# A two-layer graph kernel: column passes layer by layer, or row ranges through both layers in turn

## The chip, the cores and the metric

The kernel runs on one core of a Trainium2 chip. The metric is the device time of one execution in microseconds (us); less is better. The profiled execution is one such execution, with a trace of every instruction and transfer.

## What is computed

x is 8192 x 128 and adj 8192 x 8192, all float32 (256 MB of adjacency). Cut to what matters:

```
def L0(x, adj):                                   # layer one
    m = x @ W_msg + b_msg
    logits = (m @ W_q) @ (m @ W_k).T / sqrt(128) + gate_bias
    agg = (sigmoid(logits) * adj * adj) @ m       # the "gate"
    u = relu(concat([x, agg], axis=1) @ W_upd + b_upd)
    return layernorm(u) * gamma + beta
def L1(x, adj):                                   # layer two
    a = adj + I;  d = 1 / sqrt(a.sum(-1))
    return relu(((a * d[:, None] * d[None, :]) @ x) @ W + b)     # the "hop"
x = layernorm(x + L0(x, adj))
x = layernorm(x + L1(x, adj))
```

Both layers need every element of the adjacency. Layer two needs layer one's result x1 of all rows, and the degree (row sum) of every row.

## The kernel before, in words

The adjacency is worked on in tiles of 512 rows x 256 columns, which VectorE (DVE) turns into columns on partitions (`transpose`, L904 to L908, 128 x 1024 elements). Four such tiles make a **chunk** of 512 x 1024 elements (2.1 MB), which is loaded in four pieces of 32 partitions each (`load_chunk`, L220 to L228): SyncE's (SP's) queue loads pieces 0 and 1, ScalarE's (ACT's) queue pieces 2 and 3. There are four chunk buffers (`nat`) and eight tiles (`adjT`).

```
225:            for a in (2 * who, 2 * who + 1):
226:                src = adj[bass.ds(i0, BANK), bass.ds(j0 + a * (CH // A), CH // A)]
227:                eng.dma_start(nat[ch % NAT][a * BLK:(a + 1) * BLK, :, :],
228:                              src.rearrange("(c s) w -> s c w", s=BLK)).then_inc(nat_in[ch % NAT][who], DMA)
```

**Prologue** (L713 to L734): for each of eight groups of 1024 rows, x is transposed on TensorE (PE), m, q and k are made, q and k split into a rounded part and a rest (so that three fast products stand for one of float32), and all of it is stored to HBM.

**Layer one** (L760 to L802): four ranges of 2048 rows; in each, all eight column chunks pass. A unit is one tile. In its turn PE does `logits` of the next unit (L737, six fast matmuls), ACT the sigmoid (L560) and the square of the next tile (L551), DVE the product (L1000) and the transpose eight units ahead (L906), PE `aggregate` (L746, two float32 matmuls in two passes each), GpSimd (POOL) adds the tile to the degrees (L480, two adds of 512).

**Mid**: with all ranges done, `update` (L805), relu, transposes to rows, layernorm, residual, layernorm and the scaled y follow for each group of 1024 rows, the first two groups between the layers, the others between the first hops. ACT takes square roots (L587) and scales y (L593); DVE normalises (L1038).

**Layer two** (L826 to L889): the whole adjacency is loaded and transposed a second time. A tile's hop on PE is either plain (two float32 matmuls, L833) or, for every other tile, split: ACT rounds it (L617), POOL makes the rest (L507), and PE does six fast matmuls (L842). DVE adds the identity to diagonal pieces (L935). Each finished group of 512 rows goes through W, bias, relu, residual and layernorm in the next range; the last four at the end.

Each engine runs its own list of instructions in order, and so does each queue; waits are on semaphores. The loops are loops on the chip (`Fori`).

Of the kernel before, what the change touches and what calls it, by code (L numbers as in the profile page):

```python
# [3 lines left out]

F32 = mybir.dt.float32
F32R = mybir.dt.float32r
BF16 = mybir.dt.bfloat16
# [3 lines left out]
N, D = 8192, 128  # L27
P = 128
BLK = 32
CH = 1024  # L30
BANK = 512
RANGE = 2048
NJ = N // CH
NI = N // RANGE
A = P // BLK
KT = CH // P
V = KT // 2
C = BANK // BLK
QUARTERS = RANGE // BANK
HALVES = RANGE // CH  # L40
PAIR = 2
BODIES = NJ // PAIR
CHUNKS = PAIR * QUARTERS
UNITS = CHUNKS * V
NAT = 4
ATB = 8
HT = KT // 2
PIECE = HT * P
EPS = 1e-5
DMA = 16  # L50
START = 8

MIDS = dict(norm1=1, stat2=3, norm2=6, root1=7, root2=11, keep=15,
            upd=8, relu=13, rows=12, stat1=14, beta=12)
STAGE = (5, 21)

DIAGONAL = (0, 1, 6, 7)
TAIL = NI * BODIES - BODIES
CLOSE = 3 * UNITS // 4
OPEN = UNITS // 4  # L60
LAST = dict(copy=3, z=2, stat=4, root=10, norm=8)


def build(nc, x, adj, W_msg, b_msg, W_q, W_k, gate_bias, W_upd, b_upd, ln_gamma, ln_beta, W1, b1, out):

    q_dram = nc.dram_tensor("q_split", (P, 2, N), F32, kind="Internal").ap()
    k_dram = nc.dram_tensor("k_split", (P, 2, N), F32, kind="Internal").ap()
    m_dram = nc.dram_tensor("messages", (NJ, P, CH), F32, kind="Internal").ap()
    agg_dram = nc.dram_tensor("aggregated", (P, N), F32, kind="Internal").ap()
    xT_dram = nc.dram_tensor("x_transposed", (P, N), F32, kind="Internal").ap()  # L70
    x1_dram = nc.dram_tensor("x_layer1", (2 * NJ, P, PIECE), F32, kind="Internal").ap()

    ctx = ExitStack()
    with ctx:
# [5 lines left out]

        nat = [sb(f"nat{n}", [P, C, CH // A]) for n in range(NAT)]
        adjT = [sb(f"adjT{n}", [P, CH]) for n in range(ATB)]

        q_sb = sb("q_sb", [P, 2, RANGE], F32R)
        k_sb = [sb(f"k_sb{n}", [P, 2, CH], F32R) for n in range(PAIR)]

        split_sb = sb("split_sb", [P, 2, CH], F32R)
        adj_hi = [q_sb[:, 0, n * CH:(n + 1) * CH] for n in range(2)] + [k_sb[n][:, 1, :] for n in range(2)]
        adj_lo = [q_sb[:, 1, n * CH:(n + 1) * CH] for n in range(2)] + [split_sb[:, n, :] for n in range(2)]
        y_hi, y_lo = ([k_sb[n][:, 0, part * PIECE:(part + 1) * PIECE] for n in range(PAIR)] for part in range(2))  # L90
        y_sb = [sb(f"y_sb{n}", [P, PIECE]) for n in range(PAIR)]
# [1104 lines left out]
```

## Time and profile before

| | us |
|---|---|
| median of 3 runs | 2796.86 (2795.97 to 2801.1) |
| span of the profiled execution | 2792.7 |
| PE busy | 2589.6 (93%) |
| DVE busy | 2145.9 (77%) |
| POOL busy | 1979.5 (71%) |
| ACT busy | 1469.0 (53%) |
| moved by DMA | 647.74 MB, 232 GB/s |

The span is from the first to the last instruction of the profiled execution. A row of a timeline reads: start in us, duration in us, engine, line, operation, output<-inputs, shape, how many instructions it merges, and in brackets the idle time before it with what ended it. A row of a group has busy time and mean ns of one, then idle time. In a view of stretches each engine's busy us stand with the number of instructions, then TensorE's granted clock (1.00 is 2.4 GHz), the DMA engines' busy share and GB/s. q1 is SP's queue, q10 is ACT's.

### The profile page before, as it was taken

The page shows a single profiled execution, that of the slowest core. Times are in us where ns is not written, and L with a number is a line of the kernel's source. Part 1 is how long each engine was busy: PE and PEld are TensorE (multiplying, and loading weights), DVE is VectorE, ACT ScalarE, POOL GpSimd, SP SyncE. Part 2 cuts the span into 40 slices and gives each one's busy share as a digit, 9 for nine tenths or more (in the row PEclk, how much of TensorE's full clock was granted, in tenths as well). Part 3 has the DMA queues.
Part 4 walks back from the last instruction along what each step waited for, and adds up shares of the span by engine and source line. Part 5 has one row for each costly group of instructions (what it writes and reads, how often), then busy time and mean ns, then how long its engine had stood idle before and what let it go on. Part 6 is the DMA issues. An engine that isn't in the chain of part 4 may idle for free.

```text
span 2792.7 us, 34302 instructions
## 1 busy us (share of the span) xinstructions
PE 2589.6 (93%) x8354; PEld 1550.0 (56%) x8354; DVE 2145.9 (77%) x2350; ACT 1469.0 (53%) x1523; POOL 1979.5 (71%) x1330
## 2 busy tenths in 40 slices
PE   6599999999999999999999999788898989899985
PEld 3266666666666666666666665445554555555553
DVE  3477777777777777777777777689888878888787
ACT  2266666666666666666666666333343333333331
POOL 0199888599888598886798885555676766676753
PEclk9799999999999999999999999899999999999998
DMA  7997988898989989799898897899999999999994
GB/s 257 287 200 179 222 191 196 211 208 203 211 183 213 221 197 214 177 217 210 198 221 195 194 217 166 216 265 287 279 280 295 310 301 288 276 303 304 307 293 89
DMA packets 595824, 647.74 MB, mean 232 GB/s; under 512 B 20819, under 2 KB 570454, under 8 KB 595286
## 3 DMA queue, kind: packets, MB, share of 16 engines
q1 hardware_dynamic: 321238, 374.79, 53.4%
q10 hardware_dynamic: 274560, 272.66, 40.8%
q8 instruction: 9, 0.15, 0.0%
q14 instruction: 17, 0.14, 0.0%
HBM read 611.72 MB, written 35.65 MB: 232 GB/s over the span
## 4 chain that ended last, share of the span: by engine, by line
PE 58%; POOL 18%; issue 17%; DVE 3%; ACTq 1%; SPq 1%; ACT 1%; DMA 0%; POOLq 0%; DVEq 0%
PE acc L749 31%; PE lg L741 25%; POOL q_sb L507 9%; POOL split_sb L507 8%; POOL k_sb L486 1%; ACTq L227 1%; PE acc L732 1%; PE lg L800 1%; DVE work L1000 0%; DVE adjT L906 0%; PE lg L700 0%; DVE stats L1024 0%; DMA stage_a<-in_x 0%; DVE stage_c L1038 0%; POOL work L480 0%
## 5 line engine op out<-in xcount | busy, mean ns | idle before, releaser
L480 POOL TENSOR_TENSOR work<-work,adjT 128x512 f32<-128x512 f32 x1024 | 1314.8, 1284 | 403.0 <-DVE work L1005 214.0
L906 DVE STREAM_TRANSPOSE adjT<-nat 128x1024 f32<-128x1024 f32 x1024 | 1223.0, 1222 | 156.2 <-DMA nat<-in_adj 66.4
L741 PE MATMUL lg<-q_sb,k_sb 128*128 128x512 f32 x3072 | 1001.3, 461 | 2.5 <-DVE k_sb L970 2.5
L749 PE MATMUL acc<-work 128*128 128x512 f32 x2048 | 965.2, 593 | 17.4 <-DVE work L1000 17.4
L1000 DVE TENSOR_TENSOR work<-lg,work 128x1024 f32<-128x1024 f32 x512 | 626.5, 1224 | 370.8 <-ACT lg L560 370.8
L560 ACT ACTIVATE lg<-lg,gb_col 128x1024 f32<-128x1024 f32 x512 | 557.1, 1088 | 538.6 <-PE lg L741 538.1
L741 PEld LDWEIGHTS lg<-q_sb,k_sb 128*128 128x128 f32 x3072 | 581.7, 189 | 338.5 <-issue 246.5
L749 PEld LDWEIGHTS acc<-work 128*128 128x128 f32 x2048 | 386.3, 189 | 310.9 <-issue 246.5
L551 ACT ACTIVATE work<-adjT 128x1024 f32<-128x1024 f32 x512 | 537.6, 1050 | 13.5 <-issue 13.5
L833 PE MATMUL acc<-adjT,y_sb 128*128 128x512 f32 x1024 | 497.3, 609 | 6.8 <-ACT k_sb L605 4.2
L507 POOL TENSOR_TENSOR q_sb<-adjT,q_sb 128x1024 fp32r<-128x1024 f32 x128 | 304.6, 2395 | 168.7 <-ACT q_sb L617 168.5
L507 POOL TENSOR_TENSOR split_sb<-adjT,k_sb 128x1024 fp32r<-128x1024 f32 x128 | 302.8, 2386 | 98.9 <-ACT k_sb L617 98.8
L833 PEld LDWEIGHTS acc<-adjT,y_sb 128*128 128x128 f32 x1024 | 198.6, 196 | 161.9 <-issue 136.6
L842 PE MATMUL acc<-q_sb,k_sb 128*128 128x512 f32 x768 | 246.3, 457 | 44.2 <-POOL q_sb L507 44.2
L617 ACT ACTIVATE q_sb<-adjT 128x1024 fp32r<-128x1024 f32 x128 | 134.0, 1054 | 270.5 <-DVE adjT L906 261.4
L842 PE MATMUL acc<-k_sb 128*128 128x512 f32 x512 | 228.8, 488 | 31.2 <-POOL split_sb L507 31.1
L617 ACT ACTIVATE k_sb<-adjT 128x1024 fp32r<-128x1024 f32 x128 | 135.3, 1058 | 225.8 <-DVE adjT L906 215.2
L842 PEld LDWEIGHTS acc<-q_sb,k_sb 128*128 128x128 f32 x768 | 145.4, 192 | 138.2 <-POOL q_sb L507 67.8
L842 PEld LDWEIGHTS acc<-k_sb 128*128 128x128 f32 x512 | 97.5, 190 | 92.8 <-POOL split_sb L507 49.3
L842 PE MATMUL acc<-split_sb,k_sb 128*128 128x512 f32 x256 | 101.3, 396 | 0.0
L494 POOL TENSOR_TENSOR stage_a<-stage_a,vec_all 128x1024 f32<-128x1024 f32 x8 | 18.9, 2368 | 104.3 <-DMA stage_a<-in_x 104.3
L1038 DVE TENSOR_SCALAR stage_c<-stage_b,mv,rstd 128x128 f32<-128x128 f32 x128 | 87.8, 753 | 0.9
(81 smaller groups left out, 779.7 us busy)
## 6 DMA issues: line engine op xcount, KB each, us to landing
nat<-in_adj ACTq DMA_DIRECT2D x520, 512.0 KB, 10.2
nat<-in_adj SPq DMA_DIRECT2D x504, 512.0 KB, 12.3
k_sb<-k_split SPq DMA_DIRECT2D x30, 1024.0 KB, 6.0
work<-messages SPq DMA_DIRECT2D x30, 512.0 KB, 6.9
k_split<-k_sb SPq DMA_DIRECT2D x8, 1024.0 KB, 7.4
q_split<-q_sb SPq DMA_DIRECT2D x6, 1024.0 KB, 5.1
q_sb<-q_split SPq DMA_DIRECT2D x6, 1024.0 KB, 8.0
x_transposed<-adjT SPq DMA_DIRECT2D x8, 512.0 KB, 8.2
```

Of the source, the lines that this page charges most:

```text
L480: nc.gpsimd.tensor_tensor(part, part, tile, ALU.add).then_inc(deg_added, 1)
L507: nc.gpsimd.tensor_tensor(adj_lo[u // 2 % 4], adjT[u % ATB][:, :], adj_hi[u // 2 % 4].bitcast(F32), ALU.subtract).then_inc(lo_ready, 1)
L551: nc.scalar.activation(sq[u % 2], adjT[u % ATB][:, :], ACT.Square).then_inc(sq_ready, 1)
L560: nc.scalar.activation(lg[u % 2][:, :], lg[u % 2][:, :], ACT.Sigmoid, bias=gb_col[:, :], scale=float(D) ** -0.5).then_inc(probs_ready, 1)
L617: nc.scalar.activation(adj_hi[u // 2 % 4], adjT[u % ATB][:, :], ACT.Copy).then_inc(hi_ready, 1)
L741: last = nc.tensor.matmul(lg[u % 2][:, bank(slot)], k_sb[n][:, kp, tile_at(2 * v + slot)], q_sb[:, qp, bank(quarter)], start=(kp == 0 and ...
L749: last = nc.tensor.matmul(acc[:, bank(quarter)], m_sb[n][:, tile_at(2 * v + slot)], gated[u % 2][:, bank(slot)], start=False, stop=False)
L833: last = nc.tensor.matmul(acc[:, bank(quarter)], y_sb[n][:, tile_at(v + slot)], adjT[u % ATB][:, bank(slot)], start=False, stop=False)
L842: last = nc.tensor.matmul(acc[:, bank(quarter)], y[:, tile_at(v - 1 + slot)], part[:, bank(slot)], start=False, stop=False)
L906: nc.vector.transpose(adjT[u % ATB][:, :].rearrange("p (k c s) -> p k c s", k=2, s=BLK), nat[ch % NAT][:, :, 2 * v * BLK:(2 * v + 2) * BLK ...
L1000: nc.vector.tensor_tensor(gated[u % 2], lg[u % 2][:, :], sq[u % 2], ALU.mult).then_inc(gated_ready, 1)
L1038: last = nc.vector.tensor_scalar(dst[:, tile_at(k)], src[:, tile_at(k)], mv[:, at + k, 0:1], rstd[:, at + k:at + k + 1], ALU.subtract, ALU ...
```

## The change

The kernel is written anew; the arithmetic of gate and hop stays as it was, tile by tile.

- **Order.** Eight ranges of 1024 rows go through layer one in turn, 64 gates each, all steps unrolled. The moment a range is done its mid makes y for the columns of the same number. From then on these columns are "finished": in a later range a tile of a finished column serves its gate and its hop ("fused"). Hops of earlier rows with the column finished last are loaded as tiles of their own ("hop only") and lie between later gates, from slot 6 on (a slot is four steps). What is left, 8 kept blocks and the 16 of the last column, comes in a tail of two hops a step.
- **Counts of the plan.** 512 gates, 512 hops (256 of them split), 800 tiles (512 for gates, of which 224 are fused, and 288 hop only), 128 + 72 chunks, 128 visits (four hops that sum into one bank of PSUM, then added to `sT` by DVE). Hops in ranges 0 to 7: 0, 16, 32, 48, 64, 80, 88, 88; in the tail 96. Slots without a hop: 16, 12, 8, 6, 6, 6, 4, 2.
- **Loads.** All are issued by SP, a chunk's four pieces in a row; two buffers for gate chunks (`nat_g`), two for hop chunks (`nat_h`), eight turned tiles. The buffers of hop chunks hold the prologue's and the mids' tiles at other times.
- **Mid.** Its pieces are put at fixed steps of the next range (`MID`). Normalising moves from DVE to ACT, the affine part to POOL; y's rows are added to `sT` in place of the identity to the adjacency. x1 and y go to HBM, and y of older columns is read back.
- **Prologue.** Chunk 0's stands ahead of the gates, the others' at fixed steps (`PRO`) of range 0. One product of W_q and W_k replaces two projections.

The core of the diff (the old code, which it removes, is described above):

```diff
-NAT = 4
-ATB = 8
+RING = 8
+SPLIT = 2
+SQR = 3
+LEAD = 5
+HOP_SLOT = 6
+KEPT_BACK = 8
+SPLIT_V = (1, 3)
+
+MID = dict(evac0=-3, deg=0, evac1=1, deg_rd=1, cols=0, upd=3, relu=4, beta=4, rows=5, stat1=6, root1=7, inv1=8,
+           norm1=8, affine=9, stat2=11, root2=12, inv2=13, norm2=13, y=14, yhi=15, ylo=16, x1=14, keep=17, yt=20, yadd=21)
+FIN = dict(res=-4, z=1, scale=2, bias=3, stat=4, root=5, inv=6, norm=6, out=7)
+PRO = dict(xt=0, xt_rd=1, mt=1, mt_rd=2, m=2, m_rd=3, qhi=3, qlo=4, k=4, khi=5, klo=5, keep=6)
...
+        for q in range(SLOTS):
+            col, own = (rg + q // 2) % NC, 2 * rg + q % 2
+            fused = col < rg
+            now = 0
+            if q >= HOP_SLOT and todo:
+                ahead = sum((rg + p // 2) % NC < rg for p in range(q, SLOTS))
+                now = max(0, min(len(todo), 2 - fused, -(-(len(todo) + ahead) // (SLOTS - q)) - fused))
+            units = [(b, v) for b, c in todo[:now] for v in range(V)] + [(own, v) for v in range(V) if fused]
...
+        def load_chunk(eng, hop_only, n):
+            block_, col = plan.chunks[hop_only][n]
+            nat, came = (nat_h if hop_only else nat_g)[n % 2], (h_in if hop_only else g_in)[n % 2]
+            for a in range(A):
+                src = adj[block_ * RB:(block_ + 1) * RB, col * CW + a * (CW // A):col * CW + (a + 1) * (CW // A)]
+                eng.dma_start(nat[a * BLK:(a + 1) * BLK, :, :],
+                              src.rearrange("(c s) w -> s c w", s=BLK)).then_inc(came, DMA)
...
+            for step in range(STEPS):
+                rg, at = divmod(step, RANGE)
+                for t in plan.tiles_of[step]:
+                    if t.v == V - 1 and t.chunk + 2 < len(plan.chunks[t.hop_only]):
+                        if not t.hop_only or plan.chunk_range[t.chunk + 2] == plan.chunk_range[t.chunk]:
+                            sp.wait_ge(turned, t.n + 1)
+                            load_chunk(sp, t.hop_only, t.chunk + 2)
...
+                if (c := at_mid("x1", step)) is not None:
+                    keep_x1(c)
+                if (c := at_mid("keep", step)) is not None and c < NC - 1:
+                    first = [i for i, r in enumerate(plan.chunk_range) if r == c + 1][:2]
+                    sp.wait_ge(x1_kept, DMA * (c + 1))
+                    sp.wait_ge(yhi_rd, c + 1)
+                    for i in first:
+                        load_chunk(sp, True, i)
+                    keep_y(c)
...
+            def normalise(dst, src):
+                for k in range(KT):
+                    last = nc.scalar.activation(dst[:, tile_at(k)], src[:, tile_at(k)], ACT.Identity,
+                                                bias=nmr[:, k:k + 1], scale=rstd[:, k:k + 1])
+                return last
...
+            for step in range(STEPS):
+                if step + 1 < GATES:
+                    logits(step + 1)
...
+                for t in plan.hops_of[step]:
+                    hop(t, step)
+                if step < GATES:
+                    aggregate(step)
...
+            def add_hop(w):
+                visit = visits[w]
+                dve.wait_ge(hop_done, visit.last_hop + 1)
+                to = half_of(sT[:, col_at(visit.block // 2)], visit.block % 2)
+                new = permuted(hop_ps[:, bank(w % 2)], 2)
...
+            for step in range(STEPS):
+                if step < GATES:
+                    gate(step)
+                for w in closing.get(step, ()):
+                    add_hop(w)
+                turn_to(first_tile(step + 1) + LEAD, step)
```

`keep_x1` on SP waits for the second norm of the mid and stores x1 (0.5 MB); `keep_y` waits for y's split and stores y (0.8 MB). `turn_to` issues DVE's transposes up to five tiles ahead of the next step's; a transpose waits for its chunk, and for those that used the tile's place before. From column 8 on, SP also loads k (1 MB) and messages (0.5 MB) for every eight gates.

## Rows read from the trace of the kernel before

**Rows 1.** Stretches of the span: us, then busy us and instructions of each engine.

```profile
0.00:125.50 125.50, 71.26 (x240) 37.47 (x240) 48.16 (x42) 33.17 (x31) 1.37 (x10) 0.87 0.88 279
125.50:1744.00 1618.50, 1612.11 (x5232) 978.79 (x5233) 1228.23 (x1042) 1076.35 (x1041) 1314.83 (x1024) 1.00 0.88 202
...
1774.00:2772.00 998.00, 887.78 (x2812) 523.55 (x2812) 837.55 (x1135) 349.79 (x433) 658.66 (x294) 0.96 1.08 281
```

**Rows 2.** Timeline of two gates in layer one.

```profile
999.36 1.95 PE L741 MATMUL lg<-q_sb,k_sb 128*128 128x512 f32 x6
...
1001.34 1.09 ACT L560 ACTIVATE lg<-lg,gb_col 128x1024 f32<-128x1024 f32 x1 [1.04 <-PE lg L741]
...
1002.36 1.05 ACT L551 ACTIVATE work<-adjT 128x1024 f32<-128x1024 f32 x1
...
1002.46 1.95 PE L741 MATMUL lg<-q_sb,k_sb 128*128 128x512 f32 x6
1002.53 1.23 DVE L1000 TENSOR_TENSOR work<-lg,work 128x1024 f32<-128x1024 f32 x1 [0.73 <-ACT lg L560]
...
1003.67 1.24 DVE L906 STREAM_TRANSPOSE adjT<-nat 128x1024 f32<-128x1024 f32 x1
...
1004.24 1.88 PE L749 MATMUL acc<-work 128*128 128x512 f32 x4
```

**Rows 3.** Timeline of PE, two hop pairs of layer two.

```profile
1780.16 1.88 PE L833 MATMUL acc<-adjT,y_sb 128*128 128x512 f32 x4
...
1783.26 1.88 PE L833 MATMUL acc<-adjT,y_sb 128*128 128x512 f32 x4
```

**Rows 4.** Chain of waits from 2040 to 2110 us, shares by line.

```profile
by line: issue 43.5%; POOL q_sb L507 30.0%; POOL split_sb L507 25.3%; POOL k_sb L486 3.6%; POOLq L506 0.5%; POOLq L486 0.3%; POOLq L516 0.1%
```

**Rows 5.** DMA in layer two, 2040 to 2400 us, both queues.

```profile
DMA packets 107471, 105.77 MB, mean 294 GB/s; under 512 B 3608, under 2 KB 106570, under 8 KB 107466
```

**Rows 6.** DMA from 94 to 101 us (ACT's queue), then 890 to 896 us (SP's).

```profile
DMA packets 1508, 1.50 MB, mean 214 GB/s; under 512 B 48, under 2 KB 1508, under 8 KB 1508
...
q10 hardware_dynamic: 1508, 1.50, 112.7%
...
DMA packets 1240, 1.24 MB, mean 206 GB/s; under 512 B 34, under 2 KB 1239, under 8 KB 1240
...
q1 hardware_dynamic: 1240, 1.24, 112.3%
```

**Rows 7.** DMA from 887 to 889 us, k and messages on SP's queue.

```profile
DMA packets 219, 0.83 MB, mean 416 GB/s; under 512 B 16, under 2 KB 16, under 8 KB 219
```

**Rows 8.** Timelines: prologue (25 and 26 us), degrees, an update between hops.

```profile
25.60 1.23 DVE L970 TENSOR_TENSOR k_sb<-acc,k_sb 128x1024 fp32r<-128x1024 f32 x1 [0.49 <-ACT k_sb L537]
...
26.06 1.04 PE L700 MATMUL lg<-ident,stage_a 128*128 128x128 f32 x8
...
1744.44 3.63 PE L800 MATMUL lg<-ones,work 128*128 128x1 f32 x32
...
1789.46 1.02 PE L809 MATMUL lg<-x_col,w_ut 128*128 128x512 f32 x2
...
1792.89 1.88 PE L833 MATMUL acc<-adjT,y_sb 128*128 128x512 f32 x4
```

**Rows 9.** ACT and DVE in the seam, from timelines; then groups of the page.

```profile
1769.51 2.45 ACT L593 ACTIVATE stage_b<-stage_c,dinv_now 128x128 f32<-128x128 f32 x8 [1.16 <-DVE stage_c L1038]
...
1755.89 1.68 DVE L1024 BATCH_NORM_STATS2 stats<-lg 128x6 f32<-128x128 f32 x8 [6.48 <-PE lg L700]
...
L480 POOL TENSOR_TENSOR work<-work,adjT 128x512 f32<-128x512 f32 x1024 | 1314.8, 1284 | 403.0 <-DVE work L1005 214.0
...
L507 POOL TENSOR_TENSOR q_sb<-adjT,q_sb 128x1024 fp32r<-128x1024 f32 x128 | 304.6, 2395 | 168.7 <-ACT q_sb L617 168.5
...
L560 ACT ACT_TABLE_LOAD x16 | 20.5, 1283 | 0.3
```

**Rows 10.** DVE's last instruction.

```profile
2787.22 1.11 DVE L1038 TENSOR_SCALAR stage_c<-stage_b,mv,rstd 128x128 f32<-128x128 f32 x4
```

More of the change, by code:

```diff
@@ L42 @@
-BODIES = NJ // PAIR
-CHUNKS = PAIR * QUARTERS
-UNITS = CHUNKS * V
-NAT = 4
-ATB = 8
-HT = KT // 2
-PIECE = HT * P
+NC = N // CW
+SLOTS = 2 * NC
+RANGE = SLOTS * V
+GATES = NC * RANGE
 EPS = 1e-5
 DMA = 16
[L51 to L61, printed above, removed]
+RING = 8
@@ new lines, in hops_before, with mid_ps, y_of @@
+        def hops_before(step):
+            return sum(len(h) for h in plan.hops_of[:step])
+        def mid_ps(c):
+            return lg[0] if c == NC - 1 else hop_ps
+        fused_loads = [(rg, c) for rg in range(NC) for c in range(rg - 1)]
+        late = [n for n, w in enumerate(visits) if w.first_hop >= hops_before(plan.tail) and w.col < NC - 2]
+        def y_of(t):
+            rg = t.gate // RANGE
+            if t.gate >= 0 and t.col < rg - 1:
+                return fused_loads.index((rg, t.col)) % 2
+            if t.gate < 0 and t.visit in late:
+                return (len(fused_loads) - 1) % 2
+            return len(fused_loads) % 2 if t.col == NC - 1 else 2
@@ L253, in _, with last_use @@
+        def last_use(f):
+            rg, c = fused_loads[f]
+            return max(t.hop for t in gates[rg * RANGE:(rg + 1) * RANGE] if t.col == c)
+        last_hop_chunk = [max(i for i, r in enumerate(plan.chunk_range) if r == rg) if rg in plan.chunk_range else -1
+                          for rg in range(NC)]
         @block.sync
         def _(sp):
[L255 to L263 removed]
@@ new lines, in sigmoid, with high @@
+            def sigmoid(g):
+                act.wait_ge(logits_done, g + 1)
+                nc.scalar.activation(lg[g % 2][:, :], lg[g % 2][:, :], ACT.Sigmoid, bias=gb_col[:, :],
+                                     scale=float(D) ** -0.5).then_inc(probs, 1)
+            def high(t):
+                act.wait_ge(turned, t.n + 1)
+                if t.split >= SPLIT:
+                    act.wait_ge(hop_done, splits[t.split - SPLIT].hop + 1)
+                nc.scalar.activation(adj_hi[t.split % SPLIT][:, :], adjT[t.n % RING][:, :], ACT.Copy).then_inc(hi_done, 1)
@@ L801, in _, with degrees @@
+            def degrees(c):
+                pe.wait_ge(deg_done, 2 * (c + 1) * RANGE)
+                pe.wait_ge(klo_rd, NC)
+                if c < NC - 1:
+                    pe.wait_ge(added, visits_before((c + 1) * RANGE))
+                else:
+                    pe.wait_ge(gated, GATES)
+                for k in range(KT):
+                    last = nc.tensor.matmul(mid_ps(c)[:, k:k + 1], degp[:, tile_at(k)], ones[:, :],
                                             start=True, stop=True)
@@ new lines, in _, with turn_to, first_tile @@
+            due = [0]
+            until = [t.gate for t in tiles]
+            for step in range(STEPS):
+                for t in plan.hops_of[step]:
+                    until[t.n] = step
+            def turn_to(limit, step):
+                while due[0] < min(limit, len(tiles)) and (due[0] < RING or until[due[0] - RING] <= step):
+                    turn(tiles[due[0]])
+                    due[0] += 1
+            def first_tile(step):
+                return next((t.n for s in plan.tiles_of[step:] for t in s), len(tiles))
```

1589 lines of the change are left out of this document (719 added, 870 removed).

## The prediction

> **What bounds the kernel now.** I read the stretches first. Layer one (125.5 to 1744 us) keeps PE busy 1612 of 1618.5 us at full clock; layer two (1774 to 2772 us) keeps it busy 888 of 998, with the DMA engines at a share of 1.08 and 281 GB/s; ahead of both lie 125.5 us in which PE works 71 [rows 1]. Next the timeline of layer one: a gate starts every 3.10 us (logits at 999.36 and 1002.46), and DVE's product ends 0.48 us before PE's aggregate begins (1002.53 + 1.23 against 1004.24) [rows 2]. So layer one is PE, with ACT and DVE half a microsecond behind. In layer two a pair of hop tiles, one plain and one split, costs PE 3.10 us where nothing holds it (1780.16 to 1783.26) [rows 3]; 256 pairs are 794 us of the 998. The chain there is POOL's split (55%) and "issue" (44%) [rows 4]. The view of queues then gives the number that decides: the two queues together move layer two's data at 294 GB/s [rows 5], one queue alone moves the adjacency at 206 (SP, pieces 0 and 1) or 214 (ACT in the prologue, all four pieces of a chunk in turn) [rows 6], and tiles over all 128 partitions at 416 [rows 7].
>
> **The change, part by part.**
>
> Loads. 256 chunk loads become 200 (128 for gates, 72 for hops; eight blocks keep a hop for the tail), 537 MB become 419, and 1024 transposes 800. But SP issues all of it, where ACT issued half. At 0.21 MB/us, the lone queue, a chunk of 2.1 MB takes 10.0 us; at the two queues' 0.294 it would take 7.1. I take 10.0, because ACT's stretch has the very order of pieces that SP will have. On one queue 419/0.21 = 1997 us, and 166 MB of other transfers at 0.416 some 400: 2400 us.
>
> The Trainium skill ("DMA: Bandwidth & Descriptors", section "Issuing engines are not separate DMA queues") says otherwise: who issues a DMA makes no difference but for the time of issuing it. By that rule a chunk would keep its 7.1 us, and the sum would be the first rival's.
>
> PE. 512 gates at 3.10 are 1587 us, the hops 794. A mid (degrees, update, two sets of eight transposes) costs half of L800's 3.63, 3.43 (1789.46 to 1792.89) and twice 0.9: 7.0 us. A column of the prologue costs 5.5 (transposes 1.04 and half an update, twice) [rows 8]. With eight of each PE's floor is close to 2490 us, 300 below the span: what the prologue, the seam, layer two's excess over its pairs (204) and the end cost now.
>
> Head. K of chunk 0 is split at 25.60 + 1.23 [rows 8]; logits follow: 28 us, against 125.5.
>
> Range 0: 64 x 3.10 = 198; seven columns of the prologue 38; for each, the matmul for m waits for a transpose and a copy on DVE behind the gate (2 x 1.23 less 0.48), 14 in all. 251 us. Its DMA (16 chunks, 28 MB) needs 228, beside that.
>
> Ranges 1 to 7, PE: 448 x 3.10 + 416 hops x 1.55 + 7 mids x 7.0 = 2083 us. In steps with hops the other engines keep up: POOL needs 2.6 and, for every other hop, 2.4 [rows 9], 3.8 on average, in 4.65 us. So I cost high, low and turn there at nothing; POOL has least cover, and if it lagged by a split in every pair the loss would be up to 0.3 us a step. DVE's add of a hop sum has no row; half a gate's elements give 0.6 us, a whole gate 1.23 [rows 2]. I take 0.6, under a hop step that leaves DVE about 2; without that cover 128 of them are 79 us.
>
> The mids' work on ACT and DVE falls into the first 22 steps of a range, which up to range 5 are bare gates (ACT has 0.96 us to spare in a step, DVE 0.65, and 0.48 of slack [rows 2]). Normalising goes to ACT: eight activations are 2.45 us [rows 9]; the next sigmoid is queued behind them, and they wait for DVE's inverse. Gate to gate is then 1.24 turn + some 0.6 inverse + 2.45 + 1.09 + 1.23 = 6.6 against 3.10: 3.5 us lost, twice. Each square root changes ACT's table there and back, 1.28 each [rows 9]: about 1.1 lost beyond what is to spare, twice. Moments (1.68 on DVE and their aggregates [rows 9]) lose 1.4, twice; scaling y, its split and the degrees 2. Together 14 us a mid, 98 for seven. Bounds: nothing, if PE's own 7 us of mid work cover it, and double.
>
> SP's queue. This is what I take to be dear. There are two buffers: chunk n+2 may start when the last tile of n is turned, and is wanted five steps less a turn later, 14.3 us. With 10.0 us of moving that fits, while the queue is free: eight bare gates (24.8 us) need two chunks and 1.6 MB of k and messages, 24 us. But at step 14 SP waits for x1 (the end of the second norm) with the load for steps 20 to 23 behind it. It starts 3 us after step 14 begins, follows a 0.5 MB store, and lands at about 16; DVE wants its first tile at 7.5, and holds gate 16 until it has it, since the turn stands ahead of that gate: 8 us. Then "keep" puts two hop chunks (20 us) and y (2 us) ahead of the chunk for steps 24 to 27: 20 us more. Ranges 1 to 5: 28 each, 140. In ranges 6 and 7 hops lengthen the steps to 4.65: 17 each. 174 in all. Bounds: 0, and 220 if every range lost as much as the queue is behind.
>
> Hop-dense slots need 23 of their 24.8 us on the queue: nothing lost.
>
> Tail: 96 hops need 24 chunks, two of them loaded by then: 22 x 10.0; 10 MB of columns, residual and output, 24; SP held by the last mid and PE by the last y, some 10 each. Then the last tile's chain: turn 1.24, hop 1.4, add 0.6, z 1 (as eight transposes), scale 2.45, bias 2.4 (as L507), residual 1.2, moments 2.3, root and inverse 1.2, norm 2.45, store 4.4 (DVE's last row to the span's end [rows 10]): 21. 285 us; PE alone would need 149 and 21.
>
> The sum: 28 + 251 + 2083 + 98 + 174 + 285 = 2919 us of span. The span now is 2792.7, the median of the runs shown 2796.9, 4 more: 2923; I say 2925.
>
> **The rivals.**
>
> Faster (the other side): one queue keeps the two queues' 0.294. At 7.1 us a chunk the mids' waits are 16 and 8 us (96 in all) and the tail 222: 2778, with the 4 us some 2784. Between 10.0 and 7.1 the total falls by about 48 us for each microsecond, and crosses today's time at 7.4 us, 285 GB/s. For it: SP's stretch had only pieces 0 and 1. Against it: ACT's, with all four in turn, 214 GB/s for seven microseconds [rows 6]. The rule cited above from the Trainium skill would bear this one out.
>
> Hidden: the queue is as slow, but the mids' waits do not reach PE. All of the 174 gone gives 2750, three quarters 2794. For it: each range's total on the queue is 4 to 9% below PE's. Against it: DVE's turn precedes the next gate in its queue, so a late tile stops PE, whatever the lead.
>
> Slower still: with one chunk at a time the queue stands empty between issue and first byte, and bare gates are paced by it. If 2 us go with every chunk, eight gates need 28 us for 24.8, some 30 times: 3015. It decides where a chunk takes over 12.4 us from issue to issue.
>
> Not what it says: fused tiles are loaded twice after all. 256 chunks alone would hold the queue for 2960 us, so over 3000. The plan's counts exclude it; 0.01.
>
> **How the numbers follow.** My forecast, 2925 with its own range of 2830 to 3000, has 0.62; slower still 0.13; one queue as fast 0.11, nearly all of it faster; hidden waits 0.13, of which 0.06 faster, 0.05 within 0.2% and 0.02 slower. So faster 0.16, same 0.05, slower 0.79; 0.2% (5.6 us) is about what a measurement of this kernel can tell from no change. Leaving out two in ten, the range reaches from 2775, with the fast queue inside, to 3050.
>
> **What the profile of the changed kernel would show.** The adjacency on SP's queue alone, at 205 to 217 GB/s whenever nothing else moves. In ranges 1 to 5 two holes in PE, near steps 15 and 19, with DVE's transpose idle for the load of nat_g, 8 and 20 us; between them short ones of about 3.5 us, where ACT's sigmoid stands behind a norm. Elsewhere steps of 3.10 us (bare) and 4.65 (one hop). In the tail DVE waiting for nat_h, a chunk in some 10 us, PE busy about half. First logits near 27 us.
>
> It would be wrong if one queue moved the four pieces at nearly 300 GB/s; if SP came to step 14 with the load for step 20 already landed; or if, with the queue that slow, PE's holes lay in the hop steps, which I cost at nothing.

## The result, and the profile after

The changed kernel takes 3057.23 us (median of 4 runs, 3054.42 to 3072.71) against 2796.41 us before (4 runs, 2793.14 to 2801.1): a ratio of 1.0938, with a 95% interval of 1.0908 to 1.0968. The forecast was 2925 us, with a range of 2775 to 3050 and a chance of 0.79 for slower. The side was right; the time lies 7 us above the range, and the loss is 261 us where 128 were forecast.

First the page of the profiled execution: the engines' busy time, SP's queue (packets, MB, share of 16 DMA engines' time), the chain that ended last by engine, and the groups of DVE's transposes (line, form, count | busy us, mean ns | idle before, and what ended most of it).

```profile
PE 2624.5 (86%) x8326; PEld 1582.3 (52%) x8326; DVE 1728.4 (57%) x1929; ACT 1515.2 (50%) x1729; POOL 1992.3 (65%) x1321
...
q1 hardware_dynamic: 494550, 586.62, 87.5%
...
PE 57%; DMA 15%; SPq 8%; issue 7%; ACT 6%; DVE 5%; POOL 3%; DVEq 0%; POOLq 0%; ACTq 0%
...
L881 DVE STREAM_TRANSPOSE adjT<-nat_g 128x1024 f32<-128x1024 f32 x512 | 623.5, 1225 | 353.9 <-DMA nat_g<-in_adj 218.0
...
L881 DVE STREAM_TRANSPOSE adjT<-nat_h 128x1024 f32<-128x1024 f32 x288 | 345.8, 1220 | 190.8 <-DMA nat_h<-in_adj 190.7
```

PE has 35 us more work than before (2624.5 us against 2589.6), but DVE stands 408.7 us for chunks, and SP's queue with its transfers holds 23% of the chain. The view of stretches, cut at the second gate's logits and at the last gate, answers to [rows 1]:

```profile
0.00:29.50 29.50, 16.15 (x36) 8.61 (x37) 8.69 (x8) 7.36 (x8) 7.99 (x14) 0.98 0.95 193
29.50:2701.50 2672.00, 2400.68 (x7646) 1443.14 (x7644) 1561.42 (x1617) 1403.02 (x1507) 1846.55 (x1250) 0.95 0.89 198
2701.50:3057.30 355.80, 207.65 (x649) 130.57 (x647) 158.25 (x306) 104.77 (x214) 137.74 (x59) 0.79 0.74 151
```

The head of 125.5 us has become 29.5, as forecast. PE is idle for 271 us in the ranges and for 148 in the tail, and the tail has the poorer row: its DMA engines are busy 0.74 of the time and move 151 GB/s. The tail is 96 hops, so it is not PE that makes it 356 us long.

I measured the length of each step from the start of one gate's logits to the next, and took 3.10 us and 1.55 for each hop from it; what is left is that step's loss. PE's own work for the mids is taken out of it and stands in PE's row. By part, in us:

| part | forecast | measured |
|---|---|---|
| head | 28 | 29.5 |
| range 0 | 251 | 262.2 |
| ranges 1 to 7, PE | 2083 | 2080 |
| their mids on ACT and DVE | 98 | 104 |
| chunks late at steps 16 and 20 | 174 | 189 |
| hop slots, from step 22 on | 0 | 37 |
| tail | 285 | 355.8 |
| span | 2919 | 3057.3 |

The tail is over by 71 of the 138 us that the sum lacks, the ranges by 55, range 0 by 11.

### The profile page after: what moved, and what is told of

Same layout as the page of the kernel before. It is cut to its first block, busy times and chain, and to the rows that moved or that the text cites. A ratio compares the mean times of both kernels' runs of the same rounds, so it can differ in the third digit from the quotient of the medians.

```text
span 3057.3 us, 25976 instructions
## 1 busy us (share of the span) xinstructions
PE 2624.5 (86%) x8326; PEld 1582.3 (52%) x8326; DVE 1728.4 (57%) x1929; ACT 1515.2 (50%) x1729; POOL 1992.3 (65%) x1321
## 2 busy tenths in 40 slices
DMA packets 494685, 588.27 MB, mean 192 GB/s; under 512 B 18387, under 2 KB 453334, under 8 KB 494550
## 3 DMA queue, kind: packets, MB, share of 16 engines
q1 hardware_dynamic: 494550, 586.62, 87.5%
## 4 chain that ended last, share of the span: by engine, by line
PE 57%; DMA 15%; SPq 8%; issue 7%; ACT 6%; DVE 5%; POOL 3%; DVEq 0%; POOLq 0%; ACTq 0%
PE acc L748 20%; PE lg L733 16%; PE hop_ps L773 10%; PE hop_ps L780 8%; DMA nat_h<-in_adj 7%; SPq L266 6%; DMA nat_g<-in_adj 5%; DVE adjT L881 3%; DMA nat_h<-in_x 2%; DVE sq L888 1%; ACT lg L560 1%; ACT nat_h L588 1%; DMA k_sb<-k_split 1%; POOL degp L475 1%; ACT sq L556 1%
## 5 line engine op out<-in xcount | busy, mean ns | idle before, releaser
L748 PE MATMUL acc<-sq,m_sb 128*128 128x512 f32 x2048 | 1008.6, 616 | 190.3 <-DVE sq L888 190.1
L481 POOL TENSOR_TENSOR adj_lo<-adjT,adj_hi 128x1024 fp32r<-128x1024 f32 x256 | 609.4, 2382 | 691.9 <-ACT adj_hi L567 691.6
L888 DVE TENSOR_TENSOR sq<-lg,sq 128x1024 f32<-128x1024 f32 x512 | 621.3, 1213 | 691.8 <-ACT lg L560 691.5
L881 DVE STREAM_TRANSPOSE adjT<-nat_g 128x1024 f32<-128x1024 f32 x512 | 623.5, 1225 | 353.9 <-DMA nat_g<-in_adj 218.0
L475 POOL TENSOR_TENSOR degp<-degp,adjT 128x512 f32<-128x512 f32 x496 | 635.7, 1282 | 76.7 <-DVE adjT L881 39.6
L748 PEld LDWEIGHTS acc<-sq,m_sb 128*128 128x128 f32 x2048 | 393.0, 196 | 541.8 <-issue 352.8
L477 POOL TENSOR_TENSOR degp<-degp,adjT 128x512 f32<-128x512 f32 x496 | 634.8, 1280 | 38.9
L556 ACT ACTIVATE sq<-adjT 128x1024 f32<-128x1024 f32 x512 | 537.8, 1050 | 64.3 <-DVE adjT L881 64.3
L773 PE MATMUL hop_ps<-adjT,y_f 128*128 128x512 f32 x1024 | 497.5, 610 | 17.5 <-issue 12.4
L780 PE MATMUL hop_ps<-adj_hi,y_s 128*128 128x512 f32 x1024 | 442.2, 473 | 56.7 <-POOL adj_lo L481 56.7
L881 DVE STREAM_TRANSPOSE adjT<-nat_h 128x1024 f32<-128x1024 f32 x288 | 345.8, 1220 | 190.8 <-DMA nat_h<-in_adj 190.7
## 6 DMA issues: line engine op xcount, KB each, us to landing
nat_g<-in_adj SPq DMA_DIRECT2D x512, 512.0 KB, 11.2
nat_h<-in_adj SPq DMA_DIRECT2D x288, 512.0 KB, 10.3
m_sb<-messages SPq DMA_DIRECT2D x56, 512.0 KB, 13.4
q_sb<-q_split SPq DMA_DIRECT2D x14, 512.0 KB, 11.2
```

The lines of the kernel that those rows point to most:

```text
L475: nc.gpsimd.tensor_tensor(to, to, first, ALU.add).then_inc(deg_done, 1)
L477: nc.gpsimd.tensor_tensor(to, to, second, ALU.add).then_inc(deg_done, 1)
L481: nc.gpsimd.tensor_tensor(adj_lo[t.split % SPLIT][:, :], adjT[t.n % RING][:, :], adj_hi[t.split % SPLIT][:, :].bitcast(F32), ALU.subtract) ...
L556: nc.scalar.activation(sq[g % SQR][:, :], adjT[t.n % RING][:, :], ACT.Square).then_inc(squared, 1)
L748: last = nc.tensor.matmul(acc[:, bank(h)], m_sb[j % 2][:, tile_at(2 * t.v + slot)], sq[g % SQR][:, bank(slot)], start=(at in (0, V) and sl ...
L773: last = nc.tensor.matmul(to, y_f[n][:, tile_at(t.v + slot)], adjT[t.n % RING][:, bank(slot)], start=(t.v == 0 and slot == 0), stop=False)
```

## The experiments

Numbers given as "loss at steps 16 to 21" and "from step 22 on" are sums over ranges 1 to 7, measured as above (in the changed kernel 195, of which 6 are PE's own transposes for y, and 37). The kernel before ran beside each set of four; its medians were 2797.4 to 2800.5 us.

**1. SP's order in the tail.** In the changed kernel SP issues, in turn, a chunk, the load of a residual tile (L386), a chunk, the store of a result (L392). Here is a part of its queue in the tail of the changed kernel:

```profile
2873.63 0.34 SPq L386 DMA_DIRECT2D nat_g<-x_layer  x1
2874.02 2.26 SPq L266 DMA_DIRECT2D nat_h<-in_adj  x4
2892.46 1.85 SPq L392 DMA_DIRECT2D out<-nat_g  x4
2894.36 2.12 SPq L266 DMA_DIRECT2D nat_h<-in_adj  x4
2909.25 0.34 SPq L386 DMA_DIRECT2D nat_g<-x_layer  x1
```

From 2838 us on a chunk goes out every 15 to 20 us, and always right behind a residual or a result. The view of SP's waits in that stretch (line waited for: us in total, times, longest) says what it stands for:

```profile
SPq L392 <- ACT nat_g L588: 113.9, 8, 17.1
SPq L386 <- DVE nat_g L970: 85.2, 6, 22.2
```

```diff
-FIN = dict(res=-4, z=1, scale=2, bias=3, stat=4, root=5, inv=6, norm=6, out=7)
+FIN = dict(res=0, z=1, scale=2, bias=3, stat=4, root=5, inv=6, norm=6, out=11)
```

> In the tail alone, the load of the residual tile (res -4 to 0) and the store of the result (out 7 to 11) stand later in SyncE's order, where what they wait for is done before SyncE comes to them. Theory (SyncE's waits for these two hold back the chunk behind them, so that one chunk at a time is in flight): the tail of 356 us shrinks by 55 to 75 us, the time to 2980 to 3005 us, and the waits before lines 386 and 392 in the tail, 85 and 114 us, go to nearly nothing. Rival (the tail is paced by what one queue can carry, and the waits only fill time that it has anyway): 3045 to 3060 us, with the waits moved to line 266.

Measured: 2993.78 us (2988.47 to 3002.16), ratio to before 1.070 (1.068 to 1.072), 63 us less than the changed kernel. The tail is 292.3 us; the ranges are unchanged. The same two waits, and the stretch of the tail:

```profile
SPq L392 <- ACT nat_g L588: 36.6, 4, 16.9
...
SPq L386 <- DVE nat_g L970: 9.6, 1, 9.6
```

```profile
2694.00:2986.30 292.30, 196.07 (x649) 121.96 (x647) 168.13 (x306) 104.75 (x214) 137.95 (x59) 0.87 0.90 184
```

The theory holds, though a part of the waits stays: same bytes, same queue, and the DMA share rises from 0.74 to 0.90. Where SP waits for ACT's third norm, the next chunk waits too, though its buffer is free.

**2. x1 one step later.** The store of x1 stands behind the load for step 20 in place of ahead of it.

```diff
-norm2=13, y=14, yhi=15, ylo=16, x1=14, keep=17, yt=20, yadd=21
+norm2=13, y=14, yhi=15, ylo=16, x1=15, keep=17, yt=20, yadd=21
```

> Only the store of the normalised rows (x1) moves one step later in SyncE's order, behind the load of the chunk for step 20. Theory (that chunk is late because SyncE waits for the second normalisation ahead of it): the hole of 6 to 7 us at step 16 goes in every range after the first, 3010 to 3030 us. Rival (the queue has to carry the same bytes between steps 10 and 24, so the hole moves to step 20): the hole at 16 goes, the one at 20 grows by as much, and the time stays within 12 us of 3057.

Measured: 3033.48 us (3026.44 to 3037.24), ratio 1.0836 (1.0818 to 1.0854), 24 us less. The hole at step 16 is gone in every range; the one at step 20 grew from 17.2 to 21.6 us in range 1 and from 19.1 to 22.8 in range 2. The loss at steps 16 to 21 fell from 195 to 166. The time lies 3 us above the theory's range. Both were partly right: the wait is the cause of the first hole, and about a third of what it cost comes back at the second.

**3. "Keep" behind the next gate chunk.** This is what SP's queue does near step 20 of range 2 in the changed kernel:

```profile
628.30 0.34 SPq L374 DMA_DIRECT2D x_layer<-nat_h  x1
628.69 2.63 SPq L266 DMA_DIRECT2D nat_g<-in_adj  x4
635.61 13.24 SPq L266 DMA_DIRECT2D nat_h<-in_adj  x8
648.90 2.38 SPq L378 DMA_DIRECT2D y_whole<-y_f  x1
651.32 0.56 SPq L379 DMA_DIRECT2D y_split<-y_s  x1
651.92 9.51 SPq L266 DMA_DIRECT2D nat_g<-in_adj  x4
```

And these are DVE's transposes in the same stretch that had to wait:

```profile
641.52 1.25 DVE L881 STREAM_TRANSPOSE adjT<-nat_g 128x1024 f32<-128x1024 f32 x1 [6.67 <-DMA nat_g<-in_adj]
...
674.29 1.25 DVE L881 STREAM_TRANSPOSE adjT<-nat_g 128x1024 f32<-128x1024 f32 x1 [18.82 <-DMA nat_g<-in_adj]
```

The gate chunk goes out right behind x1, and lands 12.8 us later, 6.67 too late; the next is issued from 651.92 on, behind eight pieces for hops and two stores, and is 18.82 us late. Here the whole "keep" goes behind it.

```diff
-x1=14, keep=17, yt=20, yadd=21
+x1=14, keep=19, yt=20, yadd=21
```

> Only the place in SyncE's order where the first two hop chunks and y are moved (the wait for the high half of y, eight pieces, the wait for the low half, two stores) goes from step 17 to step 19, which puts it behind the load of the gate chunk for step 24. Theory (that chunk is late because SyncE stands at the waits for y ahead of it, not because the queue is too slow): the hole of 17 to 27 us at step 20 falls below 9 us in ranges 1 to 7, and the time by 50 to 110 us to 2945 to 3005 us, some of it coming back at steps 24 to 31 where the hop chunks now stand behind. Rival (the queue is the limit): the hole only moves to steps 24 to 31 and the time stays within 20 us of 3057.

Measured: 3006.62 us (2994.97 to 3013.47), ratio 1.073 (1.069 to 1.077), 51 us less. The hole at step 20 is down to 0.9 us in ranges 1 to 5, and to 10 and 8 in the last two; the loss at steps 16 to 21 fell from 195 to 77, but that from step 22 on rose from 37 to 111. DVE's and PE's waits in the ranges, the changed kernel first, then this one:

```profile
DVE adjT L881 <- DMA nat_g<-in_adj: 218.0, 25, 22.8
DVE adjT L881 <- DMA nat_h<-in_adj: 30.9, 7, 10.9
...
PE lg L733 <- DMA k_sb<-k_split: 11.8, 3, 7.6
```

```profile
DVE adjT L881 <- DMA nat_g<-in_adj: 85.7, 23, 6.8
DVE adjT L881 <- DMA nat_h<-in_adj: 66.1, 15, 12.9
...
PE lg L733 <- DMA k_sb<-k_split: 55.5, 9, 13.3
```

So most of the wait for gate chunks goes, and over half of what went turns up as waits for hop chunks and k. The gain is at the lower edge of the theory's, the time 2 us above its range; the queue has too much to carry in these steps, whatever comes first.

**4. All three moves in SP's order.** The edits of 1, 2 and 3 together, with the one queue.

> The same three moves in SyncE's order (res 0, out 11, x1 15, keep 19), but with the one queue of the changed kernel. Theory (order is the larger part, the second queue the smaller): 2860 to 2930 us, within 70 us of the version with two queues. Rival (with the waits gone, the one queue's rate sets the mids): 2950 us and more, with holes of over 10 us at steps 24 to 31.

Measured: 2885.23 us (2881.08 to 2891.71), ratio 1.0315 (1.028 to 1.0349), 172 us less than the changed kernel: more than the three alone (63 + 24 + 51 = 138). The loss at steps 16 to 21 is 25 us, that from step 22 on 107, and the tail 280.2 us. The holes at steps 22 and 23, about 11 us in range 1, are of the kind the rival foresaw, two steps earlier; the total is still the theory's.

**5. A second queue.** Half of each chunk's pieces go to ACT's queue, as before the change, in the order of the changed kernel; the first two gate chunks and the first two hop chunks of each range stay whole on SP's (`turned_at` is the step in which DVE turns a tile; ACT waits one step later).

```diff
-                            load_chunk(sp, t.hop_only, t.chunk + 2)
+                        load_chunk(sp, t.hop_only, t.chunk + 2, (0, 1))
...
+                for t in turned_at.get(step - 1, ()):
+                    if follows(t):
+                        act.wait_ge(turned, t.n + 1)
+                        load_chunk(act, t.hop_only, t.chunk + 2, (2, 3))
```

> Pieces 2 and 3 of every chunk but the first of each stream are issued on ScalarE's queue, one step after VectorE has turned the tile that frees the buffer; all else as in the changed kernel. Theory (one queue carries some 0.2 MB per us, two some 0.29, and this is the cause of the holes at steps 16 and 20 of each layer-one end): a chunk lands in 7 to 8 us instead of 10 to 11, the holes at step 20 (17 to 27 us in ranges 1 to 7) shrink to below 8 us each, those at step 16 to below 3, and the tail by some 40 us: 2790 to 2880 us. Rival (the 16 engines are shared by both queues, so a second queue saves only issue time): chunks still land in 10 us or more and the time stays within 25 us of 3057.

Measured: 2963.86 us (2958.79 to 2965.49), ratio 1.0579 (1.0561 to 1.0596), 93 us less. The tail is 302.4 us and the loss from step 22 on 10, but the hole at step 20 is longer than with one queue. At the same place as above, range 2:

```profile
664.70 1.25 DVE L898 STREAM_TRANSPOSE adjT<-nat_g 128x1024 f32<-128x1024 f32 x1 [24.39 <-DMA nat_g<-in_adj]
```

Neither expectation holds. The hole at step 16, the hop slots and the tail gain. That can be the second queue's rate, or that ACT's halves of the chunks no longer stand behind SP's waits for x1, residuals and results; experiment 9 tells the two apart. It does nothing for step 20: SP's half of the gate chunk still stands behind eight pieces and y.

**6. Pieces over all partitions, on one queue.** Sixteen pieces of 128 KB, the arithmetic unchanged.

```diff
-            for a in range(A):
-                src = adj[block_ * RB:(block_ + 1) * RB, col * CW + a * (CW // A):col * CW + (a + 1) * (CW // A)]
-                eng.dma_start(nat[a * BLK:(a + 1) * BLK, :, :],
-                              src.rearrange("(c s) w -> s c w", s=BLK)).then_inc(came, DMA)
+            for c in range(C):
+                src = adj[block_ * RB + c * BLK:block_ * RB + (c + 1) * BLK, col * CW:(col + 1) * CW]
+                eng.dma_start(nat[:, c, :], src.rearrange("s (a w) -> a s w", a=A)).then_inc(came, DMA)
```

> One queue as in the changed kernel, but a chunk is loaded by 16 pieces of 32 rows, each over all 128 partitions, in place of 4 pieces of 32 partitions. Theory (the queue itself, or its 1 KB rows, set the pace): chunks land in 10 to 12 us as now, time 3040 to 3090 us. Rival (a piece over 32 partitions reaches only a part of the way into the memory, so one queue loses by their shape): chunks land in 6 to 8 us, as the tiles over 128 partitions did at 416 GB/s, and the time falls to 2800 to 2900 us.

Measured: 5129.6 us (5126.37 to 5130.28), ratio 1.8313 (1.8283 to 1.8344). Both theories missed, since issuing took over. SP's queue, and the queue's row of the page:

```profile
1998.75 9.48 SPq L266 DMA_DIRECT2D nat_g<-in_adj  x7
```

```profile
q1 hardware_dynamic: 494550, 586.62, 34.0%
```

Seven issues took 9.48 us, 1.35 each. There are 3200 of them; at 1.35 us that is an estimate of 4320 of the span's 5127.5 us, so SP is the bound. What the run does show is the time of a packet: 34.0% of 16 engines' 5127.5 us over 494550 packets is 56 ns, where the changed kernel's row gives 87 ns (87.5% of 16 x 3057.3 us). The engines were little used here, so this alone does not settle the shape.

**7. Four wide pieces.** Same count, same 512 KB, same rows of 1 KB as in the changed kernel, but each piece goes to all 128 partitions. In this experiment and in 8 and 10 the blocks of a chunk land in other places, and these kernels leave out putting them right: they do the same amount of work, but on a rearranged adjacency.

```diff
-                eng.dma_start(nat[a * BLK:(a + 1) * BLK, :, :],
-                              src.rearrange("(c s) w -> s c w", s=BLK)).then_inc(came, DMA)
+                eng.dma_start(nat[:, 4 * a:4 * a + 4, :],
+                              src.rearrange("(c s) w -> s c w", s=P)).then_inc(came, DMA)
```

> One queue, four pieces of 512 KB and rows of 1 KB to a chunk as in the changed kernel, but piece a brings 128 rows each to four slots over all 128 partitions in place of 512 rows to 32 partitions; the blocks so land in other places, and gates and hops are computed on a rearranged adjacency. Theory (a packet is slow because all 16 engines write to the same 32 partitions at a time): the median 1 KB packet takes 46 to 60 ns in place of 85, a chunk lands in 6 to 8 us, and the time falls by 60 to 130 us. Rival (one queue carries no more than 0.21 MB per us whatever it writes to): packets of 75 ns and more, landing in 10 to 11 us, time within 20 us of 3057.

Measured: 2841.84 us (2839.47 to 2846.44), ratio 1.0159 (1.0128 to 1.0191), 215 us less, with one queue and SP's order as it was; the theory had 60 to 130. A chunk's pieces land in 7.3 us (gates) and 6.4 (hops), against 11.2 and 10.3. The loss at steps 16 to 21 falls from 195 to 91, that from step 22 on from 37 to 3, the tail to 298.8 us. Here is the queue while it carries nothing but the adjacency, 637 to 648 us in the changed kernel, then 340 to 346 us in this one:

```profile
DMA packets 2351, 2.33 MB, mean 211 GB/s; under 512 B 80, under 2 KB 2351, under 8 KB 2351
```

```profile
DMA packets 2030, 2.02 MB, mean 336 GB/s; under 512 B 62, under 2 KB 2030, under 8 KB 2030
```

One queue, the same rows: 336 GB/s in place of 211, more than both queues of the kernel before (294 GB/s as a mean of 360 us, [rows 5]). The slowness is in what a piece writes to, not in the queue.

**8. Half the partitions.** Each piece goes to 64 partitions, two pieces to the lower half and two to the upper.

```diff
-                eng.dma_start(nat[a * BLK:(a + 1) * BLK, :, :],
-                              src.rearrange("(c s) w -> s c w", s=BLK)).then_inc(came, DMA)
+                eng.dma_start(nat[a // 2 * 64:a // 2 * 64 + 64, 8 * (a % 2):8 * (a % 2) + 8, :],
+                              src.rearrange("(c s) w -> s c w", s=64)).then_inc(came, DMA)
```

> As the run with spread pieces, but each piece of 512 KB goes to 64 partitions, two pieces to the lower and two to the upper half (again a rearranged adjacency). Theory (what counts is whether the packets in flight go to both halves of the partitions): the 1 KB packet stays at 75 to 90 ns and the time within 40 us of 3057. Rival (what counts is how many partitions share the packets, 32, 64 or 128): packets of 50 to 65 ns, time 2850 to 2950 us.

Measured: 3081.42 us (3070.06 to 3087.84), ratio 1.0998 (1.0967 to 1.1028). From 638 to 649 us, the adjacency alone:

```profile
DMA packets 2364, 2.34 MB, mean 213 GB/s; under 512 B 79, under 2 KB 2364, under 8 KB 2364
```

So 64 partitions of one half are no better than 32 (213 GB/s against 211), and 128 are (336). The Trainium skill states this ("SBUF — State Buffer", section "Door 1: The DMA port swizzle (why `[64,N]` ≈ `[32,N]`)"): the partitions of one half reach half of the memory's ports, and 32 of them as many as 64. The three rows agree with it.

**9. Two queues in the same half.** As experiment 5, but SP issues pieces 0 and 2, ACT 1 and 3, so that both queues start in the lower half.

```diff
-                        load_chunk(sp, t.hop_only, t.chunk + 2, (0, 1))
+                        load_chunk(sp, t.hop_only, t.chunk + 2, (0, 2))
...
-                        load_chunk(act, t.hop_only, t.chunk + 2, (2, 3))
+                        load_chunk(act, t.hop_only, t.chunk + 2, (1, 3))
```

> As the version with two queues, but SyncE issues pieces 0 and 2 of a chunk and ScalarE pieces 1 and 3, so that both queues write to the lower half of the partitions first and to the upper half next. Theory of the halves: the gain of the second queue is lost, 1 KB packets of 80 to 90 ns, 3000 to 3060 us. Rival (two groups of 32 partitions at a time are enough): packets of about 70 ns and 2950 to 2980 us, as with pieces 0, 1 and 2, 3.

Measured: 2991.79 us (2990.87 to 2995.11), ratio 1.0694 (1.0671 to 1.0716), 28 us more than with pieces 0, 1 and 2, 3, and 65 less than the changed kernel. From 1338 to 1348 us both queues carry the adjacency alone, in experiment 5, then here:

```profile
DMA packets 3409, 3.38 MB, mean 338 GB/s; under 512 B 105, under 2 KB 3409, under 8 KB 3409
```

```profile
DMA packets 2251, 2.25 MB, mean 225 GB/s; under 512 B 69, under 2 KB 2250, under 8 KB 2250
```

By rate the theory of the halves holds: two queues that start in the same half move 225 GB/s, little more than one queue (211), and with a half each 338. By time the result lies between the two theories, and the tail says why; again experiment 5, then here:

```profile
2659.60:2962.00 302.40, 203.69 (x647) 128.18 (x647) 158.49 (x306) 104.90 (x214) 137.19 (x59) 0.83 0.81 178
```

```profile
2688.70:2989.70 301.00, 200.59 (x649) 125.66 (x647) 156.63 (x306) 104.79 (x214) 138.23 (x59) 0.83 0.82 179
```

The tail is as short as in experiment 5, and the hole at step 16 as small (below 1 us in both), without the rate. What the two runs share, and the changed kernel lacks, is that ACT's halves do not stand behind SP's waits; by elimination this is where most of the 93 us of experiment 5 come from. The split over the halves, and the rate with it, is worth the other 28: the loss from step 22 on is 30 us here and 10 there, and range 0 takes 265.0 us and 258.2.

**10. Wide pieces and SP's order.** Experiments 4 and 7 together.

> One queue, with pieces over all 128 partitions (the blocks land in other places, so gates and hops are computed on a rearranged adjacency) and the three moves in SyncE's order. Theory (narrow pieces and in-order waits are the two causes of the loss and nothing else of size is left): holes at steps 16 and 20 below 3 us, tail 255 to 275 us, 2720 to 2765 us. Rival (with both gone a third wait takes their place): 2790 us and more.

Measured: 2725.27 us (2720.49 to 2728.93), ratio 0.9736 (0.9712 to 0.9759). Ranges and tail:

```profile
28.90:2468.00 2439.10, 2356.21 (x7646) 1420.63 (x7644) 1563.26 (x1616) 1403.22 (x1507) 1847.36 (x1250) 0.99 0.66 216
2468.00:2721.50 253.50, 185.94 (x647) 114.45 (x647) 169.17 (x306) 104.37 (x214) 143.00 (x59) 0.91 0.67 210
```

In the ranges no wait of DVE for a chunk is left at all; the loss is 18 us at steps 16 to 21 (13 of them in ranges 6 and 7) and 3 from step 22 on. The two causes cover more than the whole loss of 261 us: order alone takes 172 us off, wide pieces alone 215, both 332, so 55 us could be had by either. As in experiment 7 this is the time on a rearranged adjacency; a kernel with wide pieces that puts the blocks right was not tried.

**11. Two queues and SP's order.** This and the next keep the arithmetic. It joins experiments 4 and 5, and ACT issues its halves of the first two hop chunks, four pieces at step 18.

> Two queues, the tail's order (res 0, out 11), x1 at 15 and keep at 19 together, with ScalarE issuing half of the first two hop chunks too. Theory (the loss is three of SyncE's in-order waits plus the single queue's rate, and they add): tail 265 to 285 us, holes at step 16 gone, at step 20 below 6 us: 2780 to 2860 us, near the kernel before. Rival (each removal uncovers the next wait): 2880 us and more, with a hole of over 12 us left at steps 20 to 28 of each range.

Measured: 2853.34 us (2842.8 to 2857.43), ratio 1.0184 (1.0146 to 1.0222), inside the theory's range, but the loss at steps 16 to 21 is still 86 us, in ranges 1 to 5 mostly at steps 19 and 20. DVE hardly waits for chunks any more (35.1 us in the ranges). ACT's timeline in range 2 shows a new wait:

```profile
621.67 1.09 ACT L573 ACTIVATE lg<-lg,gb_col 128x1024 f32<-128x1024 f32 x1 [1.03 <-PE lg L754]
621.76 1.42 ACTq L280 DMA_DIRECT2D nat_h<-in_adj  x3
622.68 1.05 ACT L569 ACTIVATE sq<-adjT 128x1024 f32<-128x1024 f32 x1
623.20 7.65 ACTq L280 DMA_DIRECT2D nat_h<-in_adj  x1
630.90 1.09 ACT L573 ACTIVATE lg<-lg,gb_col 128x1024 f32<-128x1024 f32 x1 [7.17 <-issue]
```

Three issues took 1.42 us, the fourth 7.65, and the sigmoid stood behind it.

**12. The same, with four small moves.** ACT's pieces three steps apart, and the second norm one step later.

```diff
-                if (c := at_mid("x1", step - 3)) is not None and c < NC - 1:
-                    act.wait_ge(x1_kept, DMA * (c + 1))
-                    for i in [i for i, r in enumerate(plan.chunk_range) if r == c + 1][:2]:
-                        load_chunk(act, True, i, (2, 3))
+                for k, late_ in enumerate((17, 20)):
+                    if (c := at_mid("yhi", step + MID["yhi"] - late_)) is not None and c < NC - 1:
+                        act.wait_ge(x1_kept, DMA * (c + 1))
+                        for i in [i for i, r in enumerate(plan.chunk_range) if r == c + 1][k:k + 1]:
+                            load_chunk(act, True, i, (2, 3))
...
-norm2=13, y=14, yhi=15, ylo=16, x1=15, keep=19, yt=20, yadd=21
+norm2=14, y=15, yhi=16, ylo=16, x1=19, keep=19, yt=20, yadd=20
```

> As the version with two queues and all three moves, with four small ones more: ScalarE issues its halves of the first two hop chunks three steps apart (17 and 20) in place of four at once, where the fourth issue stood 7.65 us; the second normalisation and what follows it one step later (norm2 14, y 15, yhi 16), so that ScalarE need not stand 2.45 us for its factors; x1 at 19; the sum of y one VectorE step earlier (20). Theory (the holes left at steps 19 and 20, 11 to 13 us, are ScalarE standing at the full queue): 2750 to 2790 us, faster than the kernel before. Rival (the queues are simply full there, so the wait goes to the tiles): 2830 us and more.

Measured: 2765.64 us (2761.17 to 2768.84), ratio 0.9882 (0.9859 to 0.9906): 1.2% less than the kernel before. Ranges and tail:

```profile
26.30:2480.40 2454.10, 2361.48 (x7646) 1422.25 (x7644) 1560.61 (x1617) 1399.19 (x1507) 1849.71 (x1250) 0.99 0.81 216
2480.40:2762.70 282.30, 198.28 (x649) 124.87 (x647) 159.24 (x306) 104.76 (x214) 137.39 (x59) 0.86 0.87 191
```

The loss at steps 16 to 21 went from 86 to 17 us, that of steps 0 to 15 from 146 to 112; 23 us came back from step 22 on. How much each of the four moves gave was not measured singly.

## Why the prediction was right and wrong

**Right: the mechanism and its places.** One queue with these pieces moves 211 GB/s (forecast 205 to 217). The two holes are where they were put, with 6.67 and 18.82 us of DVE's idle time in range 2 (forecast 8 and 20), and in ranges 1 to 5 they cost 133 us against 140. PE's pace is the forecast's (3.10 us a gate, 1.55 a hop, 7.0 a mid), and the first logits come at 27.4 us (27). The mids' work on ACT and DVE costs 104 us (98), but this is in part luck: behind the two norms of range 2 PE stands 3.30 and 4.51 us (3.5 each) and loses 5.0 and 6.1, since it then runs at a lower clock (the last section has the rows), which no term of mine held; the other terms came out smaller. Bare gates run at 3.10 us on one queue, so the rival of the empty queue, 3015 us, is refuted, although its time came nearer than mine. "Hidden" is refuted by the holes.

**Wrong: the tail.** The step that failed is "22 x 10.0; ... SP held by the last mid and PE by the last y, some 10 each", which made 285 us. The tail took 355.8, with a chunk every 15 to 20 us from 2838 us on where I had 10. I had counted the residual's load and the result's store by their bytes, and not by what SP waits for ahead of them: the rule that I applied to x1 at step 14, that a load stands behind every wait ahead of it in its queue, I did not apply to the eight columns at the end. Moving these two transfers gives back 63 of the 71 us (experiment 1), and leaves 292 us, close to the sum by bytes.

**Mis-sized: the hop slots.** "23 of their 24.8 us on the queue: nothing lost" left 1.8 us. Pieces land in 10.3 to 11.2 us. The slots lost 37 us, almost all in ranges 2 to 4: DVE stands 8.0 and 10.9 us for a hop chunk near step 29 of ranges 3 and 4, 5.5 and 7.8 us for a gate chunk near step 40 of ranges 2 and 3, and in range 4 PE stands 7.6 us for k. With wide pieces they lose 3 (experiment 7).

**Mis-sized: ranges 6 and 7.** I took 17 us each, since longer steps give the queue time. They lost 55 together, in place of 34. With SP's order changed they lose 18 at steps 16 to 21, y's transposes included (experiment 4), and with wide pieces alone 27 (experiment 7): the order sets the larger part of these holes, the rate a part.

**Mis-sized: range 0.** 262.2 us in place of 251; 246 with wide pieces (experiment 7). Part of it is PE's wait for x, which is 13.4 us in the changed kernel and 5.7 with wide pieces.

**Slips that change nothing.** "256 chunks alone would hold the queue for 2960 us" holds only with the 400 us of other transfers; at 10.0 us they make 2560. The hole of 8 us at x1 is 1.8 us more than its terms give (3, 1.2 for the store and 10.0 make 14.2, not 16); 6.67 was measured.

**Wrong: why one queue is slow.** I wrote of the lone queue's rate, and named as the rival that one queue keeps two queues' speed. The runs show that the number of queues is not the cause, but whether both halves of the partitions are written at a time: one queue carries 336 GB/s to all partitions and 211 to 213 to one half, two queues 338 with a half each and 225 in the same half. The traces of before hinted at it, since the 416 GB/s of [rows 7] came from one queue too, though in packets of almost 4 KB; I put the difference down to wider tiles and did not ask whether that alone explains 0.21. The Trainium skill's rule in "DMA: Bandwidth & Descriptors" (section "Issuing engines are not separate DMA queues") agrees with the run with both queues in the same half, and not with the one with a half each; two queues with wide pieces were not tried. "SBUF — State Buffer" in the Trainium skill (section "Can I just issue two DMAs to hit both halves?") gives 6% for two transfers at once, one at partition 0 and one at 64; here two queues with a half each move 338 GB/s and one 211, some 60% more, and the measurement decides.

## What to carry to other kernels

When a queue is given more to do, list every wait in its order, not only its bytes: each wait holds back all loads behind it, and a load that is ready should be issued ahead of a transfer that has yet to wait. Before a slow transfer is put down to its queue, look at which partitions its packets write to, and compare a tile that spans all of them on the same queue. A second queue can do two things: add rate where it writes to the other half, and take its loads from behind the first queue's waits; a run in which both write to the same partitions tells the two apart. Several waits that hide one another are worth more removed together (172 us) than one by one (138).

## What was not expected of the hardware

- Rows of 1 KB to one half of the partitions move at 211 to 213 GB/s, whether 32 or 64 partitions take them, and at 336 GB/s to all 128, on the same queue. Two queues move them at 338 GB/s with a half each, and at 225 where they start in the same half.
- Issuing is not free and not constant. On SP seven issues of 128 KB pieces over all partitions took 9.48 us; on ACT the fourth of four pieces in a row took 7.65 us. What sets the time of the former was not settled.
- A hole costs more than its length. In range 2 of the changed kernel PE's first matmuls after 3.30 and 4.51 us without work take 3.78 us for four, in place of 1.88 [rows 2]; the granted clock there is 0.50 (1.2 of 2.4 GHz). The timeline's rows, then the stretches:

```profile
606.04 3.78 PE L748 MATMUL acc<-sq,m_sb 128*128 128x512 f32 x4 [3.30 <-DVE sq L888]
...
630.62 3.78 PE L748 MATMUL acc<-sq,m_sb 128*128 128x512 f32 x4 [4.51 <-DVE sq L888]
```

```profile
606.04:609.80 3.76, 3.76 (x5) 1.70 (x6) 3.36 (x3) 1.54 (x2) 3.66 (x3) 0.50 0.07 27
...
630.62:634.40 3.78, 3.78 (x5) 1.72 (x6) 1.88 (x2) 3.78 (x9) 0.00 (x0) 0.50 1.02 226
```
